# A transformer block in macaron form on eight cores: all eight PSUM banks in one pool, and one values bank for each sequence

**Profile.** The page is one execution under the profiler, slowest core; times in us unless marked ns, Lnnn a source line. Parts: engine busy times, 40 slices in busy tenths (PEclk is TensorE's granted clock), DMA queues, the critical chain, the costliest instruction groups (busy, mean ns, idle before and its releaser), DMA issues.

```text
span 154.2 us, 3458 instructions; the slowest of 8 cores (153.6 to 154.2 us)
## 1 busy us (share of the span) xinstructions
PE 146.0 (95%) x1170; PEld 127.1 (82%) x1170; DVE 119.3 (77%) x401; ACT 84.4 (55%) x166; POOL 25.8 (17%) x95
## 2 busy tenths in 40 slices
PE   5989999979997999999998999999999999999993
PEld 4778999969996899766764577669979999999992
DVE  1558869998689699997766998776969896696563
ACT  4365644912512985798999687965842153331310
POOL 3886081002560000024300000200000100000000
PEclk9999999999999999999999999999999999999999
DMA  4899600000000000000000000000000000100001
GB/s 80 186 269 311 200 0 2 0 4 0 0 0 0 8 0 0 0 4 0 0 0 4 2 0 4 0 0 4 2 0 4 0 2 0 37 2 0 0 4 34
DMA packets 4145, 4.49 MB, mean 29 GB/s; under 512 B 544, under 2 KB 3104, under 8 KB 4128
## 3 DMA queue, kind: packets, MB, share of 16 engines
q1 hardware_dynamic: 4128, 4.27, 10.2%
HBM read 4.01 MB, written 0.26 MB: 28 GB/s over the span
## 4 chain that ended last, share of the span: by engine, by line
PE 65%; DVE 14%; ACT 7%; issue 6%; DMA 4%; SPq 2%; POOL 1%; DVEq 0%; ACTq 0%
PE bank L1265 15%; PE bank L1207 10%; PE bank L1209 8%; PE bank L1208 8%; DVE x_sb L1021 5%; PE bank L1365 4%; DMA x_sb<-in_x_dram 4%; ACT probs L803 3%; PE bank L1336 2%; DVE mx L1114 2%; PE bank L1349 2%; PE bank L1353 2%; DVE hid L997 2%; PE bank L1369 2%; PE bank L1350 2%
## 5 line engine op out<-in xcount | busy, mean ns | idle before, releaser
L1207 PE MATMUL bank<-x_hi,w_hi 128*128 128x256 f32 x144 | 44.7, 311 | 2.7 <-DVE hid L997 1.4
L1209 PE MATMUL bank<-x_lo,w_hi 128*128 128x256 f32 x144 | 40.3, 280 | 0.0
L1208 PE MATMUL bank<-x_hi,w_lo 128*128 128x256 f32 x144 | 40.3, 280 | 0.0
L1265 PE MATMUL bank<-w_raw,hid 128*128 128x128 f32 x288 | 37.8, 276 | 0.2
L1265 PEld LDWEIGHTS bank<-w_raw,hid 128*128 128x128 f32 x288 | 34.9, 191 | 0.8 <-DVE hid L997 0.3
L750 ACT ACTIVATE act_g<-bank 128x512 f32<-128x512 f32 x27 | 16.2, 601 | 32.5 <-PE bank L1209 32.5
L1207 PEld LDWEIGHTS bank<-x_hi,w_hi 128*128 128x128 f32 x144 | 27.2, 189 | 6.0 <-DVE hid L997 2.2
L997 DVE TENSOR_TENSOR hid<-act_g,bank 128x512 f32<-128x512 f32 x36 | 24.6, 683 | 8.4 <-PE bank L1209 8.3
L1208 PEld LDWEIGHTS bank<-x_hi,w_lo 128*128 128x128 f32 x144 | 27.3, 189 | 0.1
L1209 PEld LDWEIGHTS bank<-x_lo,w_hi 128*128 128x128 f32 x144 | 27.3, 190 | 0.0
L803 ACT ACTIVATE probs<-bank 128x512 f32<-128x512 f32 x48 | 25.0, 593 | 2.8 <-PE bank L1350 2.7
(11 more groups left out here) (154 smaller groups left out, 224.3 us busy)
## 6 DMA issues: line engine op xcount, KB each, us to landing
w_raw<-in_experts_dram SPq DMA_DIRECT2D x8, 256.0 KB, 6.6
w_raw<-in_experts_dram SPq DMA_DIRECT2D x11, 128.0 KB, 6.1
x_sb<-in_x_dram SPq DMA_DIRECT2D x2, 128.0 KB, 4.0
wa_raw<-in_att_w_dram SPq DMA_DIRECT2D x1, 176.0 KB, 6.0
out_dram<-x_sb SPq DMA_DIRECT2D x1, 128.0 KB, 2.8
out_dram<-x_sb SPq DMA_DIRECT2D x2, 64.0 KB, 1.6
small<-in_small_dram SPq DMA_DIRECT2D x1, 28.0 KB, 3.6
```

Of the source, the lines that this page charges most:

```text
L1207: t_.matmul(o, a_hi, m_hi, start=start, stop=False)
L1208: t_.matmul(o, a_lo, m_hi, start=False, stop=False)
L1209: return t_.matmul(o, a_hi, m_lo, start=False, stop=stop)
L1265: ins = t_.matmul(down_of(c, j), hid[:, c % 3, tokens], w_raw[:, e, 2, h * P:(h + 1) * P], start=h == 0, stop=h == 1)
```

**Timings so far.**

| | before |
|---|---|
| time, median of 3 runs | 155.94 us (155.91 to 156.22) |
| profiled execution, its own time | 155.95 us |
| its span on the slowest core | 154.2 us (153.6 to 154.2 over the cores) |
| TensorE matmul busy | 146.0 us, 95% |
| VectorE busy | 119.3 us, 77% |
| ScalarE busy | 84.4 us, 55% |
| GpSimd busy | 25.8 us, 17% |
| granted TensorE clock, mean | 1.000 |

**Reference program.**

```python
# mixture of experts: 8 routed experts (top 2 of 8 for each token) and a shared one, hidden size 256
scores = softmax(x @ gate_w); topk_w, topk_idx = top_k(scores, 2); topk_w /= sum(topk_w)
for e in range(8):
    hid = silu(x @ w_gate[e]) * (x @ w_up[e])
    y = y + w_per_expert[:, e:e + 1] * (hid @ w_down[e])
y + silu(x @ ws_gate) * (x @ ws_up) @ ws_down

# attention: 16 heads of 8 values, 4 heads of keys and values, causal
q, k, v = x @ Wq.T, x @ Wk.T, x @ Wv.T
v = v * sigmoid(x @ Wg.T)
q, k = rotary(rms_norm(q)) * q_gain, rotary(rms_norm(k))
# each head is cut into two halves of 4 values, and each half attends by itself
a1 = causal_attn(q1, k1, v1, 1 / sqrt(4), mask)      # v1, v2: halves of v
a2 = causal_attn(q2, k2, v2, 1 / sqrt(4), mask)
y = concatenate([a1 - lp * a2, a1 + lp * a2], axis=-1) @ Wo.T

x = x + 0.5 * ffn(layernorm(x)); x = x + attn(layernorm(x)); x = x + 0.5 * ffn(layernorm(x))
```

**Change tried.**

- The gate and up products no longer have a bank each: all eight banks are in the pool, and each gate or up product gets one from the planner. A gate product waits until its bank was read, no longer for the reader of the gate product before it.
- `values` of the four steps of a sequence accumulate in one bank. The stationary slice of v1 for step hp holds the values in columns 8 hp to 8 hp + 3 of its 32 and the twos in column 8 hp + 4, zeros elsewhere, so each step adds to 8 of the 32 rows of a block. The copy (keep_o), turn_o, the reciprocals (denominators) and the division (normalise) are made once for a sequence instead of four times, the last two on four times as many elements.
- The gated v is made by one instruction of VectorE, in place over eg, and laid out in v1 by two copies on GpSimd (spread_v). v1 holds 1,088 values per partition and sequence instead of 512, and as many are cleared.
- The last expert's down product goes to one bank like all others; the semaphore that let the first half be collected while the second was made is gone.
- AHEAD, PREFER and PATIENCE, the planner's priorities, have new values, so the orders on all engines are new. The tables are left out here.

```diff
@@ -50,6 +50,8 @@
 RSQRT_MAGIC, NEWTON = 0x5F3759DF, 3
 BLOCK = 2
 TOP, DATA = 8, 20
+VSTEP = GRP // HPS
+VROW = KVH * GRP + VSTEP
...
 PIECES = [(0, 0), (0, 1)] + [(n, None) for n in range(1, NE)]
-WORK_BANKS = 6
+WORK_BANKS = 8
 WARM_UP = (10, 4)
 WARM_MATMUL = 0.215
-PATIENCE = 0.01
-
-AHEAD = (1478.45, -27.27, 339.69, 305.68, 82.66, -134.59)
+PATIENCE = 0.049
...
-UNIT = {"scores", "mix", "values"}
-BANKED = UNIT | {"turn_x", "turn_v", "logits", "down_proj", "project", "turn_k", "turn_q", "turn_m", "turn_o", "turn_ya", "out_proj"}
+UNIT = {"scores", "mix"}
+BANKED = UNIT | {"gate_proj", "up_proj", "values", "turn_x", "turn_v", "logits", "down_proj", "project", "turn_k", "turn_q", "turn_m", "turn_o", "turn_ya", "out_proj"}
...
-            read_g = "silu_mul" if (c - 1) // NE in TANH_RUNS else "silu"
-            step(T, "gate_proj", c, after=[("x_lo", l), ("split_lo", n + 1) if n else ("split_first_lo", 0), back(read_g, 1)]
+            step(T, "gate_proj", c, after=[("x_lo", l), ("split_lo", n + 1) if n else ("split_first_lo", 0), back("hidden", 2)]
                  + ([("warm_up", 1)] if c == 0 else []))
-            step(S, "silu", c, after=[("gate_proj", c), back("hidden", 2)])
-            step(T, "up_proj", c, after=[("gate_proj", c), ("split_lo", n + 1) if n else ("split_first_lo", 1), back("hidden", 1)])
+            step(S, "silu", c, after=[("gate_proj", c), back("hidden", 2)], frees_bank=None if f in TANH_RUNS else ("gate_proj", c))
+            step(T, "up_proj", c, after=[("gate_proj", c), ("split_lo", n + 1) if n else ("split_first_lo", 1)])
             if f in TANH_RUNS:
-                step(V, "silu_mul", c, after=[("silu", c)])
-            step(V, "hidden", c, after=[("silu_mul" if f in TANH_RUNS else "silu", c), ("up_proj", c), back("down_proj", 3)])
+                step(V, "silu_mul", c, after=[("silu", c)], frees_bank=("gate_proj", c))
+            step(V, "hidden", c, after=[("silu_mul" if f in TANH_RUNS else "silu", c), ("up_proj", c), back("down_proj", 3)], frees_bank=("up_proj", c))
             step(T, "down_proj", c, after=[("hidden", c)])
             step(V, "collect", c, after=[("down_proj", c), back("collect", 1), None if ORDERS[f][n] == E else ("weights", f)],
...
-        step(V, "gated_v", b, after=[("keep_qkv", b), ("clear_v", b)])
+        step(V, "gated_v", b, after=[("keep_qkv", b)])
+        step(G, "spread_v", b, after=[("gated_v", b), ("clear_v", b)])
...
-            before_it = ("normalise", *of(1)) if n else None
+            valued = lambda k: ("more_values" if k[1] else "values", *k)
...
-                step(T, "mix", b, u, after=[("place_m", b, hp), ("unmask_k", b, hp // 2), ("values", *of(2)) if n >= 2 else None])
-                step(S, "exp", b, u, after=[("mix", b, u), ("values", *of(2)) if n >= 2 else None], frees_bank=("mix", b, u))
-            step(T, "values", b, hp, after=[("exp", b, end - 1), ("gated_v", b), ("turn_o", *of(2)) if n >= 2 else None])
-            step(S, "keep_o", b, hp, after=[("values", b, hp), ("turn_o", *of(2)) if n >= 2 else None],
-                 frees_bank=("values", b, hp))
-            step(T, "turn_o", b, hp, after=[("keep_o", b, hp)])
-            step(V, "denominators", b, hp, after=[("turn_o", b, hp), before_it])
-            step(V, "normalise", b, hp, after=[("denominators", b, hp), last("combine", b - 1)], frees_bank=("turn_o", b, hp))
-        step(V, "times_lambda", b, after=[("normalise", b, HPS - 1), ("make_lambda",)])
+                step(T, "mix", b, u, after=[("place_m", b, hp), ("unmask_k", b, hp // 2), valued(of(2)) if n >= 2 else None])
+                step(S, "exp", b, u, after=[("mix", b, u), valued(of(2)) if n >= 2 else None], frees_bank=("mix", b, u))
+            step(T, *valued((b, hp)), after=[("exp", b, end - 1), ("spread_v", b), valued((b, hp - 1)) if hp else None])
+        step(S, "keep_o", b, after=[valued((b, HPS - 1))], frees_bank=("values", b, 0))
+        step(T, "turn_o", b, after=[("keep_o", b)])
+        step(V, "denominators", b, after=[("turn_o", b), last("normalise", b - 1)])
+        step(V, "normalise", b, after=[("denominators", b), last("combine", b - 1)], frees_bank=("turn_o", b))
+        step(V, "times_lambda", b, after=[("normalise", b), ("make_lambda",)])
         step(V, "combine", b, after=[("times_lambda", b)])
         step(T, "turn_ya", b, after=[("combine", b)])
         step(S, "ya_hi", b, after=[("turn_ya", b), last("out_proj", b - 1)])
...
-        g_ps, u_ps = bank[0], bank[1]
-        work_ps = bank[2:2 + WORK_BANKS]
+        work_ps = bank[0:WORK_BANKS]
...
-        v1 = sb("v1", [P, BATCH, SUB, 2, KVH, GRP])
+        v1 = sb("v1", [P, BATCH, SUB, HPS * VROW])
...
         def down_of(c, j):
 
-            if c == RUNS * NE - 1 and j:
-                return g_ps[:, 0:DIM]
             return ps_of("down_proj", c)[:, j * DIM:(j + 1) * DIM]
...
+        def v_spread(b, j):
+
+            return v1[:, b, j].rearrange("p (h c) -> p h c", h=HPS)[:, :, 0:KVH * GRP].rearrange("p h (r c) -> p h r c", c=GRP)
...
-                g.memset(v1[:, b, :, :, :, HALF:HALF + 1], 2.0).then_inc(v_cleared, 1)
+                for j in range(SUB):
+                    ins = g.memset(v_spread(b, j)[:, :, :, HALF:HALF + 1], 2.0)
+                ins.then_inc(v_cleared, 1)
+
+            def spread_v(b):
+
+                pool.wait_ge(v_gated, b + 1)
+                for j in range(SUB):
+                    ins = g.tensor_copy(v_spread(b, j)[:, :, :, 0:HALF].rearrange("p (h a) r d -> p h a r d", a=2),
+                                        eg[:, j].rearrange("p (a r h d) -> p h a r d", a=1, r=KVH, h=2).broadcast_to((P, 2, 2, KVH, HALF)))
+                ins.then_inc(v_done, 1)
...
                 act.wait_ge(g_done, c + 1)
                 if c >= 2:
-                    act.wait_ge(hid_done, c - 1)
+                    bank_used(act, "up_proj", c - 2)
                 if f in TANH_RUNS:
-                    s.activation(act_g[:, c % 2, :], g_ps[:], ACT.Tanh, scale=0.5).then_inc(tanh_g_done, 1)
+                    s.activation(act_g[:, c % 2, :], ps_of("gate_proj", c)[:], ACT.Tanh, scale=0.5).then_inc(tanh_g_done, 1)
                 else:
-                    s.activation(act_g[:, c % 2, :], g_ps[:], ACT.Silu).then_inc(g_read, 1)
+                    read_bank(s.activation(act_g[:, c % 2, :], ps_of("gate_proj", c)[:], ACT.Silu), "gate_proj", c)
...
-                    unit_full(act, "values", *divmod(HPS * b + hp - 2, HPS))
+                    act.wait_ge(values_done, HPS * b + hp - 1)
...
-            def keep_o(b, hp):
-                n = HPS * b + hp
-                unit_full(act, "values", b, hp)
-                if n >= 2:
-                    act.wait_ge(oT_done, n - 1)
-                read_bank(s.copy(o_sb[:, n % 2, :], ps_of("values", b, hp)[:]), "values", b, hp)
+            def keep_o(b):
+                act.wait_ge(values_done, HPS * (b + 1))
+                read_bank(s.copy(o_sb[:, b], ps_of("values", b, 0)[:]), "values", b, 0)
...
             def hidden(c):
                 f, b, n, e = halves(c)
                 if c >= 3:
                     dve.wait_ge(down_done, c - 2)
-                dve.wait_ge(g_read, c + 1)
+                bank_used(dve, "gate_proj", c)
                 dve.wait_ge(u_done, c + 1)
-                v.tensor_tensor(hid[:, c % 3, :], act_g[:, c % 2, :], u_ps[:], ALU.mult).then_inc(hid_done, 1)
+                read_bank(v.tensor_tensor(hid[:, c % 3, :], act_g[:, c % 2, :], ps_of("up_proj", c)[:], ALU.mult), "up_proj", c)
 
             def collect(c):
 
                 f, b, n, e = halves(c)
-                if c < RUNS * NE - 1:
-                    dve.wait_ge(down_done, c + 1)
+                dve.wait_ge(down_done, c + 1)
                 if e != E:
...
                 for j in range(SUB):
-                    if c == RUNS * NE - 1 and j == 0:
-                        dve.wait_ge(first_down, 1)
-                    elif c == RUNS * NE - 1:
-                        dve.wait_ge(down_done, c + 1)
                     share = w_tok[:, f, j, e:e + 1]
...
             def gated_v(b):
 
                 bank_used(dve, "project", b)
-                dve.wait_ge(v_cleared, b + 1)
-                for j in range(SUB):
-                    vv = qkv[:, j, QK:QK + KV].rearrange("p (r d) -> p r d", r=KVH)
-                    gg = eg[:, j, :].rearrange("p (r d) -> p r d", r=KVH)
-                    for half in range(2):
-                        d = slice(HALF * half, HALF * half + HALF)
-                        ins = v.scalar_tensor_tensor(out=v1[:, b, j, half, :, 0:HALF], in0=gg[:, :, d], scalar=1.0,
-                                                     in1=vv[:, :, d], op0=ALU.add, op1=ALU.mult)
-                ins.then_inc(v_done, 1)
+                v.scalar_tensor_tensor(out=eg[:], in0=eg[:], scalar=1.0, in1=qkv[:, :, QK:QK + KV], op0=ALU.add,
+                                       op1=ALU.mult).then_inc(v_gated, 1)
...
```

(139 more changed lines are left out.)

15 lines of the change are left out of this document (11 added, 4 removed), and 10 rows, old and new, of the table PARTS.

**Effect.** Faster: a run takes 2.8% less time than it did.

The changed kernel took 151.89 us (median) against 156.22 us for the kernel before, measured beside it. The ratio is 0.9717, with a 95% interval of 0.9689 to 0.9745: 4.4 us less.

The account below looks back on a forecast made before the run. The prediction took TensorE to bound the kernel wherever the change acts: 155.94 - 2.2 (turn_o groups) - 1.0 (shared banks) + 0.3 (last collect) = 153.0 us, range 151.4 to 154.9; faster 0.86, same 0.05, slower 0.09.

Parts of the forecast that it names:

- TensorE bounds the kernel wherever the change acts, so work that leaves it shortens the end: Second attention stage, TensorE busy 28.07 of 29 us, and all 24.00 us of the stage behind; VectorE and ScalarE have slack.
- Six turn_o groups cost 2.2 us: Six of eight turn_o transpose groups leave TensorE, 0.36 us each by the timeline: 2.2 us less.
- Sharing the banks gives back 1.0 us of 2.8 us of waits: Matmul waits for hid (1.4 us), act_g (1.0) and behind a score maximum (0.4); part is for data, so 1.0 us less.
- The last collect adds 0.3 us: At the end, one of the last four collects, 0.33 us each, moves behind the last matmul: plus 0.3 us.
- The new order, only a risk in the forecast: Gate and up products might take banks ahead of scores, ending at 156.6 us; chance of slower 0.09.
- The feared stall of attention for want of banks: Attention stands idle some 3.5 us more than before as gate and up products take banks ahead of scores; ends at 156.6 us.

**Why the prediction was right in sign and range, and short in size.**

The forecast was 153.0 us in a range of 151.4 to 154.9, and faster; measured were 151.89 us, 4.4 us less than before where 2.9 were forecast. The outcome has two causes of about equal weight. One is the structure, shared banks and one values bank for a sequence: with both in the old order the median span of a core fell from 154.2 to 151.6 us, 2.6 us, of which the banks alone gave 1.5. The other is the new order of steps that shared banks allow: it brought the median span to 149.1 us, where the kernel before had 153.8 on that chip, 4.7 us less in all and so 2.1 us more than the structure gave. By the measured time the order weighs more (0.9905 of the time before with the structure alone, 0.9717 with the new order: 1.5 and 2.9 us), since that run in the old order spent about 1 us more outside its cores' spans, for a reason that no trace shows.

- **"TensorE bounds the kernel wherever the change acts, so work that leaves it shortens the end."** This step failed for the kernel before. It was read from busy shares, 28.07 of 29 us in the second attention stage. With the values part alone, in the old order, 24 transposes were gone and the kernel was no faster (ratio 1.0059; 0.3 us less in the median span, about 0.7 us on the cores whose clock stayed at 1.00). On top of shared banks, still in the old order, the same part took 1.1 us off the span. A busy TensorE is one with at least one matmul under way; a matmul of 256 columns shows 0.28 us and the next can start 0.12 us later, so gaps between starts hide in it. The column beside it told more: weight loads were busy for 19.00 of those 29 us, against 33.69 of 34 us from 117 to 151 us, where mixtures run alone. In the attention stretch ScalarE was busy 3.94 of 4.00 us at its exponentials, and TensorE waited for it. The Trainium skill, Perfetto Trace Analysis, section Identifying the Most-Contended Engine, says that matmul busy share is not a good measure for TensorE, and names the busy share of weight loads as one to use instead; this trace agrees, with 97% for matmuls and 66% for weight loads. But the share has to be set against a stretch of the same kinds of matmul: in the changed kernel weight loads are busy 21.25 of the same 29 us, 73%, and there the transposes cost their full price; matmuls of 512 columns start 0.23 us apart in these traces and those of 256 columns 0.12, with one weight load for each.
- **"Six turn_o groups cost 2.2 us."** The size was right, but in the new order only: with the 24 transposes put back into the changed kernel the time rose from 0.9717 to 0.9882 of the time before, 2.6 us across two chips, and the span by 2.1 us between cores of the same granted clock, 0.98. That is 0.35 to 0.43 us for four, where the timeline had given 0.36.
- **"Sharing the banks gives back 1.0 us of 2.8 us of waits."** The mechanism was right, the size too small: sharing alone, in the old order, took 1.9 us off (ratio 0.9879; 1.5 us in the median span). The idle time before the first matmul of gate and up products, 2.7 us, was nearly all bank waits: 2.4 us of it ended with a reader of the product before, and those products need only x and weights. It went to 0.0. It was also right that not all of it would come back: TensorE then waited 1.9 us for a layer norm and 0.6 us for stacked queries, in steps that the old list put next.
- **"The last collect adds 0.3 us."** It added 0.2: from the end of the last matmul to the issue of the last store passed 0.61 us before (151.61 to 152.22) and 0.81 us after (146.60 to 147.41).
- **The new order, only a risk in the forecast.** The sum had no term for it, and it was worth 2.1 us of span, 2.9 us of time. With two gate and two up products in flight the list can go on to work that is ready when VectorE or ScalarE are late: 175 matmuls between 30 and 50 us instead of 146. That early lead does not reach the end as such: at 75 us both kernels have made the same number of matmuls since 6 us, 523, and the whole difference of their spans, 4.8 us, comes in behind it. With one of each in flight, and the list made anew to allow it, the kernel was no faster than before (159.91 us against 159.52, and 155.81 for the changed kernel beside it). The feared stall of attention for want of banks did not come: TensorE does stand idle for 2.4 us between 46 and 75 us, where it did for 1.0 us before, but VectorE is busy for 28.29 of those 29 us, and no wait of TensorE in the changed kernel is longer than 1.0 us, but for the one at the start.

That the forecast fell in its range is in part luck. Its sum took 2.9 us off for the structure, and the structure gave 2.6 us of span, but by other shares than the sum had: the transposes gave less in the old order (0.3 to 1.1 us) than the 2.2 us counted, and the banks more than the 1.0 us counted. The new order's 2.1 us then came on top.

What stays open: how much of the loss with one of each in flight is the rule and how much the makeshift order that it forced on that run; by what path the early lead of the new order turns into time behind 75 us; and what the kernel with both parts in the old order does in the 1 us that its time, but not its spans, is longer. For that same reason the times of the parts don't add up (0.9879 for banks alone, 0.9905 with the values part besides, a difference within the intervals), while the spans do, 152.7 and 151.6 us.

**What to carry to other kernels.**

Before counting removed TensorE work as time, look at the weight loads and at the number of matmuls in the stretch: a stage with PE at 97% and weight loads at 66% may have room between the starts of its matmuls, and removed work then returns little. Here the same 24 transposes were worth 0.3 to 0.7 us in the old kernel, 1.1 us once the banks were shared and 2.1 us or more in the new order. The waits of matmuls whose operands had long been there were bank waits here, and all of them went; but the next item in a fixed order then decides how much arrives at the end. So the worth of more buffers is measured with the order made anew for them, and structure and order are tried apart to know which of them pays.
